# Experts' factors of q, k and v: eight experts in one product for all samples, or only each sample's two, fetched by SyncE

## The chip, the cores and the metric

The kernel runs on one core of one Trainium2 chip. The metric is the device time of one execution in microseconds (us). TensorE does the matrix products, ScalarE the activations and many copies out of PSUM, VectorE (DVE) elementwise work and reductions, GpSimd (POOL) elementwise work in SBUF, SyncE (SP) starts transfers.

## What is computed

32 samples of 114 tokens each (36 image patches, one class token, 77 text tokens), width 256, go through an embedding, one layer of causal linear attention with a residual, and one layer of softmax attention with 16 heads of 16, whose four projections are mixtures. This change touches the projections q, k and v of the second layer:

```python
pooled = hidden_states.mean(axis=1)
h = jax.nn.relu(pooled @ gw1.T + gb1)
logits = h @ gw2.T + gb2
top_vals, top_idx = jax.lax.top_k(logits, TOPK)       # 2 of 8 experts for each sample
gates = jax.nn.softmax(top_vals, axis=-1)

def _svd_moe(x, Wm, U, S, V, b, idx, gates):
    main = jnp.einsum('bsd,od->bso', x, Wm)
    Ug, Sg, Vg = (U[idx], S[idx], V[idx])             # rank 16 for each expert
    xv = jnp.einsum('bsd,bkrd->bksr', x, Vg)
    xvs = xv * Sg[:, :, None, :]
    eo = jnp.einsum('bksr,bkor->bkso', xvs, Ug)
    expert = jnp.einsum('bkso,bk->bso', eo, gates)
    return main + expert + b
```

## The kernel before

**Groups and iterations.** Four samples make a group `g` (456 token columns); groups 0 to 7 are the first layer, 8 to 15 the second ("mixture") layer over the same samples. Iteration `i` does the attention of group `i` and the projections of group `i + 1`, and it prepares group `i + 2`. The order of steps on each engine is written by hand in tables: `FIRST_ORDER` for i = 0, `LINEAR_ORDER` for 1 to 5, `MIXTURE_ORDER` for 6 to 13, two more for 14 and 15. In a table, `("XV", 2, 0)` is step XV, part 0, of group `i + 2`. Each line of a table holds one of four **blocks** of the iteration, one for each sample of the group whose attention is being done.

**Steps that matter here.**
- `XT` transposes the normalised activations; ScalarE and VectorE split them into `xnT` (rounded) and `xnT_low` (the rest), VectorE sums `pooled`.
- `G` has three parts: 0 the hidden layer of the gate; 1 the logits, whose two largest VectorE finds (`top`, `topi`); 2 the transpose of `gwide`, the gate of each expert spread over its 16 ranks, after which VectorE multiplies by the column `svals` (S) into `cT`. Between 1 and 2, GpSimd works out the gates in a chain of small instructions, with one `Exp` on ScalarE in it.
- `XV`, parts 0, 1, 2 for q, k, v: V of **all** eight experts (128 rows) times all 456 columns, six products for each part (two halves of the width, three products of upper and lower parts each); VectorE multiplies the result by `cT` into `xvs`. Where an expert was not chosen, `cT` is zero.
- `QK` (four parts) and `V` (two parts) are the projections; each ends with U (`uT_q`, `uT_k`, `uT_v`, 128 rows) times `xvs`. ScalarE writes `q_full`, `k_full` and `v_ext` from them; GpSimd makes `q_half`, `k_half`.
- `S` are the scores of a sample, `SX` its exponentials on ScalarE (two instructions, one for each half of the heads), `M` the same scores turned round, from which VectorE takes the maxima (`mtop`, two reductions, then two small copies into `mrow`), `MT` their transpose, `MX` the negative maxima spread out (`mwide`), `AV` the attention product, `TN` and `TC` transposes, `OV` and `OM` the output projection.

**The ring.** Two PSUM banks, `psA0` and `psA1`, are taken in turn by `XT`, `QK`, `V`, `MT`, `G`, `XV`, `OV` in TensorE's order. A step that takes a bank waits until the step **two turns earlier** has been read out of it. `M` and `S` share the banks `psS`: `M` starts only when both exponentials of the scores before it are done.

```python
                def fill(bank, event_, g, n):
                    if bank in occupant:
                        ev, was, m = occupant[bank]
                        ev.wait(pe, was, m)
                    occupant[bank] = (event_, g, n)
```

**SyncE** loads inputs and weights in the first 100 us and, in the second layer, stores the output of a group when its sums are complete (`res_ready`).

## Time and profile before

| | |
|---|---|
| Median of three runs | 600.74 us (599.97 to 600.87) |
| The profiled execution, its own time | 600.27 us |
| Its span (first to last instruction) | 598.0 us |
| TensorE busy | 562.7 us (94%) |
| VectorE busy | 419.5 us (70%) |
| ScalarE busy | 259.9 us (43%) |
| GpSimd busy | 241.7 us (40%) |
| Mean granted TensorE clock | 0.989 of full speed |
| Next `AV` of a new iteration starts at | 245.84 (i = 7), 283.44 (i = 8), 445.54 (i = 12), 486.82 (i = 13) |

Times inside the execution are in us from the span's start. A row of the timeline merges equal instructions; its second number runs from the first start to the last end, so rows of one engine overlap a little where the engine is pipelined.

### The profile page before, as it was taken

What the parts mean: (1) busy time and instruction counts of PE and PEld (TensorE: products, weight loads), DVE (VectorE), ACT (ScalarE), POOL (GpSimd) and SP (SyncE); (2) the same over time, 40 slices, a digit from 0 to 9 for tenths busy, and PEclk for the clock granted to TensorE, in tenths of its full rate; (3) what the DMA queues carried; (4) which work ended last, traced back from release to release, by engine and by line L of the source; (5) the groups of instructions that cost most, each with busy time, mean ns of one, the idle gap of its engine ahead of it and who ended that gap; (6) DMA issues with size and microseconds to landing.
All of it is one profiled execution on the core that took longest, in us unless ns stands there. A gap on an engine that the chain in (4) does not pass through costs nothing.

```text
span 598.0 us, 14579 instructions
## 1 busy us (share of the span) xinstructions
PE 562.7 (94%) x6022; PEld 441.5 (74%) x6022; DVE 419.5 (70%) x1045; ACT 259.9 (43%) x511; POOL 241.7 (40%) x278
## 2 busy tenths in 40 slices
...
GB/s 306 108 152 2 185 104 73 1 12 10 1 11 2 1 2 1 2 1 1 3 2 1 2 2 32 2 2 32 2 33 1 1 34 1 1 32 2 2 33 63
...
## 3 DMA queue, kind: packets, MB, share of 16 engines
...
q14 instruction: 16, 0.13, 0.1%
q10 hardware_dynamic: 50, 0.04, 0.0%
...
## 4 chain that ended last, share of the span: by engine, by line
PE 82%; DVE 12%; ACT 3%; DMA 1%; issue 1%; SPq 0%; POOL 0%; DVEq 0%
PE psA L540 38%; PE psS L596 14%; PE psO L675 9%; PE psO L540 8%; PE psN L686 4%; DVE mtop L973 3%; PE psN L696 2%; PE psS L614 2%; DVE probs L965 2%; PE psA L550 2%; PE psA L630 1%; ACT q_full L820 1%; DMA hid<-z 1%; DVE ctxt L1032 1%; DMA wraw<-in_w_proj 1%
## 5 line engine op out<-in xcount | busy, mean ns | idle before, releaser
L1252 POOL TENSOR_SCALAR q_half<-q_full,parity 128x456 f32<-128x456 f32 x62 | 88.9, 1444 | 102.5 <-ACT q_full L820 90.2
L973 DVE TENSOR_REDUCE mtop<-psS 114x8 f32<-114x912 f32 x64 | 67.9, 1102 | 10.9 <-PE psS L596 10.7
L965 DVE TENSOR_TENSOR probs<-psS,mask 114x912 f32<-114x912 f32 x64 | 67.7, 1099 | 8.3 <-PE psS L596 8.2
L854 ACT ACTIVATE avT<-psO 128x456 f32<-128x456 f32 x64 | 35.2, 551 | 70.7 <-PE psO L675 70.7
L840 ACT ACTIVATE probs<-psS 114x912 f32<-114x912 f32 x64 | 56.1, 929 | 21.1 <-PE psS L596 21.1
L596 PE MATMUL psS<-q_half,k_full 32*114 32x228 f32 x1024 | 64.2, 361 | 0.3 <-DVE k_full L958 0.3
L675 PE MATMUL psO<-probs,v_ext 114*32 114x114 f32 x2048 | 63.2, 264 | 0.0
L1252 POOL TENSOR_SCALAR k_half<-k_full,parity 128x456 f32<-128x456 f32 x32 | 45.2, 1423 | 41.3 <-ACT k_full L820 41.3
L675 PEld LDWEIGHTS psO<-probs,v_ext 114*32 114x32 f32 x2048 | 47.5, 109 | 16.1 <-issue 12.8
L596 PEld LDWEIGHTS psS<-q_half,k_full 32*114 32x114 f32 x1024 | 46.2, 172 | 6.0 <-issue 2.9
L1244 POOL TENSOR_TENSOR rstd<-ve,nhalf 114x4 f32<-114x4 f32 x16 | 16.7, 1045 | 80.7 <-DVE mneg L952 70.4
L864 ACT ACTIVATE ctx_high<-psN,cols 128x114 fp32r<-128x114 f32 x64 | 19.3, 352 | 56.7 <-PE psN L696 56.7
L686 PE MATMUL psN<-ident,avT 128*114 128x128 f32 x256 | 38.9, 274 | 2.7 <-ACT avT L854 2.7
L1030 DVE RECIPROCAL rden<-psN 114x16 f32<-114x16 f32 x32 | 8.1, 254 | 47.3 <-PE psN L686 47.3
L686 PEld LDWEIGHTS psN<-ident,avT 128*114 128x114 f32 x256 | 29.8, 134 | 10.4 <-issue 7.5
L831 ACT ACTIVATE v_ext<-psA 114x512 f32<-114x512 f32 x32 | 19.1, 596 | 41.2 <-PE psA L540 41.2
L871 ACT ACTIVATE xn<-hid,shiftn,rstd 114x256 f32<-114x256 f32 x62 | 32.1, 590 | 4.6 <-POOL shiftn L1246 4.6
L596 PE MATMUL psS<-k_half,q_full 32*114 32x228 f32 x512 | 33.3, 373 | 0.4
L540 PE MATMUL psO<-lw_o,ctxT 128*114 128x256 f32 x128 | 32.9, 380 | 0.0
L826 ACT ACTIVATE expo<-psA 128x456 f32<-128x456 f32 x32 | 17.5, 547 | 30.5 <-PE psA L540 30.5
L993 DVE TENSOR_TENSOR xnT_low<-psA,xnT 128x456 fp32r<-128x456 f32 x32 | 19.8, 628 | 14.1 <-ACT xnT L812 13.6
L1032 DVE TENSOR_TENSOR ctxt<-psN,rden 114x256 f32<-114x256 f32 x64 | 27.1, 424 | 2.2
...
## 6 DMA issues: line engine op xcount, KB each, us to landing
...
gath<-in_coeff,idx POOLq DMA_INDIRECT x20, 3.5
...
```

Of the source, the lines that this page charges most:

```text
L540: mm = nc.tensor.matmul(ps, lhsT, rhs, start=first and n == 0, stop=last and n == len(products) - 1)
L596: mm = nc.tensor.matmul(psS[0:T, r, 2 * cc * T:2 * (cc + 1) * T].rearrange("p (a t) -> p a t", a=2), full[stays][g % 2][rows, cc, cols], h ...
L675: mm = nc.tensor.matmul(psO[VW * (h % 4):VW * (h % 4 + 1), (h // 4) * T:(h // 4 + 1) * T], v_ext[g % 2][:, s, h], probs[s % 2][:, r * SLOT ...
L686: mm = nc.tensor.transpose(psN[0:T, n * 128:(n + 1) * 128], avT[:, n], ident[:])
L840: nc.scalar.activation(of_pair(probs[s % 2], p), pair(p), ACT.Exp).then_inc(probs_ready.of(g).sem, 1)
L854: nc.scalar.activation(avT[:].rearrange("p g t -> p (g t)"), psO[:, 0:GT], ACT.Copy).then_inc(avT_ready.sem, 1)
L871: nc.scalar.activation(xn[:, s], hid[:, sample(g, s)], ACT.Identity, bias=shiftn[:, s:s + 1], scale=rstd[:, s:s + 1]).then_inc(xn_ready.se ...
L965: nc.vector.tensor_tensor(of_pair(probs[s % 2], p), pair(p), mask[:].unsqueeze(1).unsqueeze(1).broadcast_to([T, 2, SLOTS, T]), ALU.mult).t ...
L973: nc.vector.tensor_reduce(mtop[s][:, 2 * p:2 * p + 2], pair(p), AX.X, ALU.max).then_inc(max_done.sem, 1)
L993: nc.vector.tensor_tensor(xnT_low[g % 2][:, kc], ps[:, 0:GT], xnT[g % 2][:, kc].bitcast(F32), ALU.subtract).then_inc(low_ready.sem, 1)
L1032: nc.vector.tensor_tensor(ctxt[:], ps[:, :, 0:HD], rden[:].unsqueeze(2).broadcast_to([T, HEADS, HD]), ALU.mult).then_inc(ctx_ready.sem, 1)
L1252: ins = nc.gpsimd.tensor_scalar(half[tensor][g % 2][:, cc, par], full[tensor][g % 2][:, cc], parity[:, par:par + 1], None, ALU.mult)
```

## The change

V of q, k and v is no longer resident for all experts. After `G` part 1, SyncE reads the eight chosen indices of a group from `topi` into a register one after another, and for each starts two transfers from HBM: `v_sel` (V of q, k, v of that expert, 128 partitions of 384 bytes) and `u_sel` (16 rows of 3084 bytes: U of q, k, v, and S). `XV` multiplies, for each sample, the 32 rows of its two experts by that sample's 114 columns of `x_plain` (GpSimd adds `xnT` and `xnT_low`), in full float32; four samples go to four strips of 32 output rows. GpSimd writes one more array at the end of its gate chain, `gown`, and TensorE transposes it beside `gwide`; VectorE makes one column of `cT` (for the output projection) and three of `w_sel` instead of four of `cT`. The upper and lower parts of V for q, k, v, their loads, splits on ScalarE and remainders on GpSimd go. The steps are put in another order in the second layer's table.

```diff
@@ the table MIXTURE_ORDER, pe
-        ("OM", -1, 1), ("TC", 0, 1), ("QK", 1, 3), ("MT", 0, 3),
-        ("AV", 0, 2), ("S", 0, 3), ("G", 2, 1), ("V", 1, 0), ("TN", 0, 2), ("OUT", 0, 1), ("M", 1, 0),
+        ("OM", -1, 1), ("TC", 0, 1), ("QK", 1, 3), ("G", 2, 1), ("MT", 0, 3),
+        ("AV", 0, 2), ("S", 0, 3), ("V", 1, 0), ("TN", 0, 2), ("OUT", 0, 1), ("M", 1, 0),
...
@@ pool
-        ("QM", 1, 0), ("QM", 1, 1), ("KM", 1, 0), ("KM", 1, 1), ("G", 2, 1), ("LN", 3), ("HB", 1),
+        ("QM", 1, 0), ("QM", 1, 1), ("KM", 1, 0), ("XP", 2), ("KM", 1, 1), ("G", 2, 1), ("LN", 3), ("HB", 1),
@@ TensorE
-                        products.append((u_w[name][:, cols], xvs[tensor][:]))
+                        products.append((u_sel[g % 2][:, tensor * D + cc * 128:tensor * D + (cc + 1) * 128], xvs[tensor][:]))
...
                     if n == 0:
-                        low_ready.wait(pe, g, KC - 1)
-                    products = []
+                        x_ready.wait(pe, g, 0)
+                        v_selected.wait(pe, g, 2 * G - 1)
                     for kc in range(KC):
-                        at = (slice(None), kc)
-                        products += split_products("vT_" + PROJ[n], at, g % 2, at, True)
-                    accumulate(ps[:, 0:GT], *products).then_inc(xv_filled.sem, 1)
+                        for s in range(G):
+                            rows = v_sel[:, 2 * s:2 * s + 2].rearrange("p i (r c) -> p (i r) c", r=R)
+                            mm = nc.tensor.matmul(ps[2 * R * s:2 * R * (s + 1), 0:T],
+                                                  rows[:, :, n * KC + kc], x_plain[:, kc, s * T:(s + 1) * T],
+                                                  start=kc == 0, stop=kc == KC - 1, skip_group_check=True)
+                    mm.then_inc(xv_filled.sem, 1)
@@ VectorE, G
+                        u_selected.wait(dve, g - 1, 2 * G - 1)
...
-                        for i in range(4):
-                            nc.vector.tensor_scalar(cT[:, i, span(g)], ps[:, 0:G], col("svals", i), None,
-                                                    ALU.mult).then_inc(cT_ready.sem, 1)
+                        nc.vector.tensor_scalar(cT[:, 3, span(g)], ps[:, 0:G], col("svals", 3), None,
+                                                ALU.mult).then_inc(cT_ready.sem, 1)
+                        u_selected.wait(dve, g, 2 * G - 1)
+                        xvs_ready.wait(dve, g - 1, 2)
+                        for i in range(3):
+                            nc.vector.tensor_scalar(w_sel[:, i], ps[:, G:2 * G], u_sel[g % 2][:, 3 * D + i:3 * D + i + 1],
+                                                    None, ALU.mult).then_inc(cT_ready.sem, 1)
@@ GpSimd
+                def XP(g):
+                    low_ready.wait(pool, g, KC - 1)
+                    xv_filled.wait(pool, g - 1, 2)
+                    nc.gpsimd.tensor_tensor(x_plain[:], xnT[g % 2][:].bitcast(F32), xnT_low[g % 2][:].bitcast(F32), ALU.add
+                                            ).then_inc(x_ready.sem, 1)
@@ SyncE
+                def select(g):
+                    top_ready.wait(sp, g, 1)
+                    xv_filled.wait(sp, g - 1, 2)
+                    v_filled.wait(sp, g - 2, 1)
+                    for s in range(G):
+                        for i in range(2):
+                            chosen = sp.value_load(topi[s:s + 1, i:i + 1], min_val=0, max_val=E - 1)
+                            at = slice((2 * s + i) * R, (2 * s + i + 1) * R)
+                            sp.dma_start(v_sel[:, 2 * s + i], A["v_sel"][chosen]).then_inc(v_selected.sem, 16)
+                            sp.dma_start(u_sel[g % 2][at], A["u_sel"][chosen]).then_inc(u_selected.sem, 16)
+
+                for g in range(NG, NG + 3):
+                    select(g)
                 for g in range(NG, LAST):
+                    if g + 3 <= LAST:
+                        select(g + 3)
                     res_ready.wait(sp, g, G - 1)
```

How the order moves, from the built programs (the names are the program's tiles, a wait in brackets is what the instruction waits for). TensorE at the end of the second block, before, from the last product of `QK` part 3 to `V` part 0:

```order
L540 MATMUL psA1<-xvs1,uT_k 128x456
L630 MATMUL psA0<-ident,mrow3 128x114 [waits mpart,h1_ready]
L675 MATMUL psO<-probs0,v_ext0 32x114 [waits probs_ready_mix,v_ready,res_ready]
...
L642 MATMUL psA1<-gw2T,h1 4x8 [waits h1_ready,full_ready_mix]
L540 MATMUL psA0<-mT_v_upper,xnT_low1 114x256 [waits xvs_ready,mwide_ready]
```

and now:

```order
L548 MATMUL psA1<-xvs1,u_sel1 128x456
L652 MATMUL psA0<-gw2T,h1 4x8 [waits h1_ready]
L640 MATMUL psA1<-ident,mrow3 128x114 [waits mpart,full_ready_mix]
L685 MATMUL psO<-probs0,v_ext0 32x114 [waits probs_ready_mix,v_ready,res_ready]
...
L548 MATMUL psA0<-mT_v_upper,xnT_low1 114x256 [waits xvs_ready,top_ready]
```

The logits (`gw2T,h1`) stand ahead of `MT` (`ident,mrow3`), so that `MT` now takes the bank of `QK` part 3 and waits for `full_ready_mix`, which is ScalarE's `k_full`.

TensorE from the gate transposes of the fourth block to the next iteration's `AV`, now (the rows of `OM` between `XV` 0 and `TC` are left out):

```order
L696 MATMUL psN<-ident,avT 114x128 [waits avT_ready,ctx_low_ready]
...
L657 MATMUL psA1<-ident,gwide 128x4 [waits gate,v_ready]
L658 MATMUL psA1<-ident,gown 128x4
L606 MATMUL psS<-k_half1,q_full1 114x228 [waits probs_ready_mix]
...
L669 MATMUL psA0<-x_plain,v_sel 32x114 [waits v_selected,x_ready,mwide_ready]
...
L706 MATMUL psN<-ident,ctxt 128x114 [waits ctx_ready]
...
L669 MATMUL psA1<-x_plain,v_sel 32x114 [waits cT_ready]
...
L640 MATMUL psA0<-ident,mrow1 128x114 [waits mpart,xvs_ready]
L669 MATMUL psA1<-x_plain,v_sel 32x114 [waits xvs_ready]
```

Before, `G` and `XV` 0 stood between `S` and `TN` (`ident,avT`), `XV` 1 and 2 followed `TC` directly, and `MT` was last. Now `XV` 0 follows `M`, `XV` 1 waits for `cT_ready`, and `XV` 2, last, waits for `xvs_ready` of `XV` 1.

VectorE in the fourth block, before:

```order
L1009 TENSOR_SCALAR cT<-psA1,cols 128x4 [waits gt_filled]
L1009 TENSOR_SCALAR cT<-psA1,cols 128x4 x3
L1016 TENSOR_TENSOR xvs0<-psA0,cT 128x456 [waits cT_ready,xv_filled]
L1030 RECIPROCAL rden<-psN 114x16 [waits tn_filled]
L1032 TENSOR_TENSOR ctxt<-psN,rden 114x256 [waits rden_ready]
L973 TENSOR_REDUCE mtop1<-psS 114x8 [waits m_filled] x2
```

and now:

```order
L1044 RECIPROCAL rden<-psN 114x16 [waits tn_filled]
L1046 TENSOR_TENSOR ctxt<-psN,rden 114x256 [waits rden_ready]
L982 TENSOR_REDUCE mtop1<-psS 114x8 [waits m_filled] x2
L986 CAST mrow1<-mtop1 114x4x4 [waits max_done]
L988 TENSOR_TENSOR mrow1<-mtop1,mrow1 114x4x4 [waits mpart]
L1018 TENSOR_SCALAR cT<-psA1,cols 128x4 [waits gt_filled]
L1023 TENSOR_SCALAR w_sel<-psA1,u_sel0 128x4 [waits xvs_ready,u_selected]
L1023 TENSOR_SCALAR w_sel<-psA1,u_sel0 128x4 x2
L1030 TENSOR_TENSOR xvs0<-psA0,w_sel 128x456 [waits cT_ready,xv_filled]
```

The gate columns and `xvs0` moved from ahead of the maxima to behind them. SyncE, for each of the eight indices of a group:

```order
L1443 TENSOR_LOAD topi
L1443 ISA x2
L1445 ISA
L1445 DMA v_sel<-in_v_sel 128x96
L1446 ISA
L1446 DMA u_sel<-in_u_sel 16x771
```

These seven instructions are new; the four named ISA work on registers (a check of the index, and the two addresses).

## Rows read from the trace of the kernel before

**Rows 1.** One stretch: us, busy us of PE, PEld, DVE, ACT, POOL, PEclk, DMA share, GB/s

```profile
446.00:487.00 41.00, 40.23 (x439) 31.75 (x431) 26.52 (x69) 18.55 (x34) 17.40 (x20) 1.00 0.04 12
```

**Rows 2.** Timeline of TensorE, fourth block of i = 12: start, us, line, operation

```profile
477.46 0.99 PE L675 MATMUL psO<-probs,v_ext 114*32 114x114 f32 x32
478.37 0.47 PE L614 MATMUL psS<-mwide,ones 32*114 32x456 f32 x4
...
479.54 0.48 PE L540 MATMUL psA<-xnT_low,vT_q_upper 128*128 128x456 f32 x1
...
480.90 0.60 PE L686 MATMUL psN<-ident,avT 128*114 128x128 f32 x4
481.55 1.04 PE L596 MATMUL psS<-k_half,q_full 32*114 32x228 f32 x16
482.52 0.37 PE L540 MATMUL psO<-mT_o_upper,ctx_low 128*114 128x256 f32 x1
...
483.81 0.45 PE L540 MATMUL psA<-xnT_low,vT_k_upper 128*128 128x456 f32 x1
...
486.82 0.99 PE L675 MATMUL psO<-probs,v_ext 114*32 114x114 f32 x32
```

**Rows 3.** Timeline of ScalarE, then VectorE, in the same fourth block

```profile
478.51 0.55 ACT L854 ACTIVATE avT<-psO 128x456 f32<-128x456 f32 x1 [0.45 <-PE psO L675]
479.65 1.75 ACT L840 ACTIVATE probs<-psS 114x912 f32<-114x912 f32 x2 [0.59 <-PE psS L596]
484.08 0.60 ACT L864 ACTIVATE ctx_high<-psN,cols 128x114 fp32r<-128x114 f32 x2 [2.67 <-PE psN L696]
...
480.11 0.61 DVE L1009 TENSOR_SCALAR cT<-psA,cols 128x4 f32<-128x4 f32 x4
...
482.62 2.12 DVE L973 TENSOR_REDUCE mtop<-psS 114x8 f32<-114x912 f32 x2 [0.26 <-PE psS L596]
...
485.08 0.42 DVE L1065 TENSOR_TENSOR hid<-psO,hid 114x256 f32<-114x256 f32 x1
...
485.90 1.33 DVE L1016 TENSOR_TENSOR xvs<-psA,cT 128x456 f32<-128x456 f32 x2
```

**Rows 4.** End of the second block of i = 12: TensorE, ScalarE, VectorE

```profile
467.36 0.26 PE L630 MATMUL psA<-ident,mrow 114*128 114x114 f32 x1
467.55 0.99 PE L675 MATMUL psO<-probs,v_ext 114*32 114x114 f32 x32
...
469.63 0.20 PE L642 MATMUL psA<-gw2T,h 65*4 65x8 f32 x2
...
467.56 0.64 ACT L820 ACTIVATE k_full<-psA,cols 128x456 f32<-128x456 f32 x1 [1.42 <-PE psA L540]
...
470.14 0.15 DVE L1005 FIND_INDEX8 topi<-top,psA 4x8 uint32<-4x8 f32 x1
```

**Rows 5.** TensorE's next fourth-block end after i = 6 and 7; VectorE in i = 6

```profile
230.79 0.63 DVE L958 SCALAR_TENSOR_TENSOR k_full<-expo,relu 128x456 f32<-128x456 f32 x1 [1.88 <-ACT relu L827]
...
245.84 0.99 PE L675 MATMUL psO<-probs,v_ext 114*32 114x114 f32 x32
...
263.63 0.99 PE L675 MATMUL psO<-probs,v_ext 114*32 114x114 f32 x32
...
283.44 0.99 PE L675 MATMUL psO<-probs,v_ext 114*32 114x114 f32 x32
```

**Rows 6.** SyncE by line: ns min/median/max of one issue; us to landing

```profile
L1370 SPq DMA_DIRECT2D hid<-z x9: 547/559/688, 20.8 to 175.5; - x9
...
DMA to landing us min/median/max: 2.6/2.7/4.4
...
DMA to landing us min/median/max: 1.7/1.7/1.7
```

**Rows 7.** Groups by line and shape: busy us, mean ns of one | idle before

```profile
L675 PEld LDWEIGHTS psO<-probs,v_ext 114*32 114x32 f32 x2048 | 47.5, 109 | 16.1 <-issue 12.8 <-DVE hid L1065 0.2
...
L540 PEld LDWEIGHTS psA<-xvs,uT_q 128*128 128x128 f32 x32 | 6.0, 188 | 0.6
```

More of the change, by code:

```diff
@@ L50 @@
 NCOLS = 22
-MIXES, RESTS = 8, 7
+MIXES, RESTS = 5, 4
+SEL = G * 2 * R
+VSEL, USEL = 3 * KC * R, 3 * D + 3
 ROWS = ("bproj", "g2", "b2", "ob")
@@ L306, in layer_event @@
             return LayerEvent(sem(f"{name}_lin"), sem(f"{name}_mix"), per_group)
-        hid, ident, upper, lower, plain, u_w = (k[n] for n in ("hid", "ident", "upper", "lower", "plain", "uT"))
+        hid, ident, upper, lower, plain, v_sel = (k[n] for n in ("hid", "ident", "upper", "lower", "plain", "v_sel"))
         wraw, wg, xvo_high, xvo_low, gwide, cT = (
@@ L324, in network @@
         two = sb("two", [128, PCH, 2])
-        wsum = sb("wsum", [128, D])
-        ybias = sb("ybias", [128, D])
-        yt = sb("yt", [128, D])
-        z = [sb(f"z{n}", [128, D]) for n in range(2)]
+        with ExitStack() as first:
+            wsum, ybias, yt, *z = (first.enter_context(nc.sbuf_tensor(name, [128, D], F32))
+                                   for name in ("wsum", "ybias", "yt", "z0", "z1"))
+        x_plain = sb("x_plain", [128, KC, GT])
+        w_sel = sb("w_sel", [128, 3, G])
+        gown = sb("gown", [G, G, 2, R])
+        sb("z_rest", [128, 5 * D - KC * GT - 3 * G - SEL])
+        u_sel = [sb(f"u_sel{p}", [SEL, USEL]) for p in range(2)]
         pstat = sb("pstat", [128, BLOCKS, 2, 6])
@@ L443, in network @@
         h1_ready, lg_filled = mixture_event("h1_ready"), mixture_event("lg_filled")
-        top_ready, gate = mixture_event("top_ready", 2), mixture_event("gate", 9)
+        top_ready, gate = mixture_event("top_ready", 2), mixture_event("gate", 10)
         gexp_ready = mixture_event("gexp_ready")
@@ L562, in QK @@
                             pe.wait_ge(lin_lower, 3)
+                        if g == NG:
+                            pe.wait_ge(w_lower, 3)
                     cols = slice(cc * 128, (cc + 1) * 128)
@@ L585, in V @@
                         if mix:
-                            products.append((xvs[2][:, cols], u_w["v"][:]))
+                            products.append((xvs[2][:, cols], u_sel[g % 2][:, 2 * D:3 * D]))
                         mm = accumulate(ps[0:T, i * D:(i + 1) * D], *products)
@@ L645, in G_ @@
                         ps = next_a(("G", g, n, 0), cT_ready, g, 3)
-                        gate.wait(pe, g, 8)
-                        nc.tensor.transpose(ps[:, 0:G], gwide[:].rearrange("p e r -> p (e r)"), ident[0:G, 0:G]
+                        gate.wait(pe, g, 9)
+                        nc.tensor.transpose(ps[:, 0:G], gwide[:].rearrange("p e r -> p (e r)"), ident[0:G, 0:G])
+                        nc.tensor.transpose(ps[:, G:2 * G], gown[:].rearrange("p s k r -> p (s k r)"), ident[0:G, 0:G]
                                             ).then_inc(gt_filled.sem, 1)
@@ L1017, in XV @@
                         xvs[n][:].rearrange("p (b t) -> p b t", b=G),
-                        ring("XV", g, n, 0)[:, 0:GT].rearrange("p (b t) -> p b t", b=G),
-                        cT[:, n, span(g)].unsqueeze(2).broadcast_to([128, G, T]), ALU.mult
+                        ring("XV", g, n, 0)[:, 0:T].unsqueeze(1).broadcast_to([128, G, T]),
+                        w_sel[:, n].unsqueeze(2).broadcast_to([128, G, T]), ALU.mult
                     ).then_inc(xvs_ready.sem, 1)
@@ L1334, in later_constants @@
                     pool.wait_ge(init_pool, 4)
-                def rests_vT():
-                    for n, w in enumerate("qkv"):
-                        weight_rest(6 + n, "vT_" + w)
                 def rests_o():
@@ L1401, in _ @@
                 mixes = 0
-                for n in ("mT_o", "vT_o") + tuple(f"{w}T_{n}" for n in "qkv" for w in "vm"):
+                for n in ("mT_o", "vT_o", "mT_q", "mT_k", "mT_v"):
                     sp.dma_start(plain[n][:], A[n]).then_inc(mix_loaded, 16)
@@ L1451, in program @@
             for name, shape in shapes.items():
+                if name == "vT" and n != "o":
+                    continue
                 k["plain"][f"{name}_{n}"], k["lower"][f"{name}_{n}"] = place_in_turn(f"{name}_{n}", shape)
@@ L1473, in program @@
             pass
-        for n in "qkv":
-            k["upper"][f"vT_{n}"] = place(f"vT_{n}_upper", [128, KC, ER], F32R)
+        k["v_sel"] = place("v_sel", [128, 2 * G, VSEL])
         k["gwide"] = place("gwide", [G, E, R])
         k["cT"] = place("cT", [128, 4, B])
-        k["xvo_low"] = place("xvo_low", [128, PCH * D - 3 * KC * ER - E * R - 4 * B], F32R)
+        k["xvo_low"] = place("xvo_low", [128, PCH * D - 2 * G * VSEL - E * R - 4 * B], F32R)
         network(nc, A, k, out)
```

36 lines of the change are left out of this document (19 added, 17 removed), and 12 rows, old and new, of tables (dve, pe).

## The prediction

> **What bounds the kernel now.** I read the table of busy time by stretch first. In an iteration of the second layer TensorE is busy 40.23 us of 41, VectorE 26.52, ScalarE 18.55, GpSimd 17.40, at the full clock (1.00, the 2.4 GHz level) [rows 1]. Taken alone, that says that work taken from TensorE is time gained. So next I read the timeline of one fourth block, because almost all the removed work is there, and looked for what would end last once it is gone. The reader should see three things. ScalarE's two exponentials end at 479.65 + 1.75 = 481.40, and `M` starts at 481.55 [rows 2, 3]: `XV` 0 (479.54 to 480.90) filled a hole that exists anyway. Behind `M`, VectorE's maxima, two copies, one addition, two `ctx_low` and the first of two `xvs` run back to back from 482.62 to 486.5, and `AV` of the next iteration follows at 486.82. TensorE and VectorE are level there: one cannot be shortened alone. The frame for all that follows is iteration 12, with `AV` to `AV` 445.54 to 486.82.
>
> **Work removed from TensorE.** The three parts of `XV` take 1.36 us each (480.90 less 479.54), 4.1 us together [rows 2]. The new ones have 8 products of 114 columns each; a float32 product is two instructions, so 16 instructions. `AV` has the same shape (128 rows, 32 output rows in four strips, 114 columns): 32 instructions from 477.46 to 478.37, 0.91 us [rows 2]. So a part costs 0.46, three 1.4, and TensorE is relieved of 2.7 us in each of eight iterations (i = 6 to 13). One more small transpose costs about 0.1. Eight times 2.6 is 21 us, if TensorE alone counted.
>
> **Fourth block, step by step.** `AV`, and `S` from 478.37, stay. `TN` may follow at 479.54, as `avT` is ready at 478.51 + 0.55 = 479.06 [rows 3]; the gate chain ends about 479 as before plus one small instruction, hidden behind `TN`. But `M` waits for 481.40, so it starts at 481.46 instead of 481.55 and issues until 482.43 (0.97, from 481.55 to 482.52) [rows 2, 3]: the 1.36 us taken out in front of `M` give back 0.09. Now VectorE. Maxima and copies take 2.46 us (482.62 to 485.08) [rows 3]: 482.53 to 484.99. Then come the four gate columns, 0.61 (row at 480.11), which stood in a quiet place before, and `xvs0`, 0.6 (half of 1.33 with overlap), likewise. Then the addition and `ctx_low`, 0.82 (485.08 to 485.90), and `xvs1` 0.63. In sum 484.99 + 0.61 + 0.6 + 0.82 + 0.63 = 487.65. The last `XV` waits for `xvs1`, since both use one bank with `MT` between; it starts at 487.7 and takes 0.46. `AV` would come at 488.16, **1.34 later** than 486.82. TensorE's saved 2.7 becomes waiting: for `cT_ready` and for `xvs1`.
>
> **Second block.** `G` 1 ahead of `MT` turns the ring: `MT` takes the bank of `QK` 3, which ScalarE reads until 467.56 + 0.64 = 468.20 [rows 4]. Before, `MT` started at 467.36 and `AV` at 467.55. Now 468.24 and 468.43: 0.88 later, of which 0.13 comes back where `G` 1 stood. **0.75.** `S` behind it needs `mwide` of `MT`, which still arrives under the 0.91 of `AV`. Together 2.1 us in each of the six iterations 8 to 13, **12.6 us**, with no transfer late. In i = 6 there is no `M`, and without fetch the block would gain about 2; in i = 7 nothing.
>
> **Work beside the path, at nothing.** `XP` is one addition of 912 elements on GpSimd, which is busy 17.40 of 41 us [rows 1]. It stands ahead of the second `k_half`, which cannot start before `k_full` at 468.20; were that not so, `M` of the third block would be late by its whole length. The splits of V (three on ScalarE, three on GpSimd) and 0.4 MB of loads vanish in the first layer: at most 1 us, taken as 0.
>
> **The fetch.** `topi` is complete 0.66 us after `G` 1 starts (469.63 to 470.14 + 0.15) [rows 4]: at 467.36 + 0.66 = 468.02; SyncE starts at 468.1. Nothing else stands in its queue then. For each of eight indices it does a register load, four register instructions, two issues. An issue takes 0.547 to 0.688 us [rows 6]; with an address from a register I take the middle, 0.62. The load is in no row. It cannot cost less than nothing; the smallest transfer lands after 1.7 us [rows 6], the other end. It is one instruction of the same queue rather than a transfer with a receipt, so I take it as the nearest row of that queue, 0.56; the four register instructions 0.06 each, an allowance. A pair: 0.56 + 0.24 + 1.24 = **2.04 us**. The last V is issued after 7 x 2.04 + 0.80 = 15.1 and lands 2.7 later [rows 6]: 17.8 after the start, U 18.4. Hence V at 485.9, U at 486.5.
>
> The Trainium skill (DMA: Bandwidth & Descriptors, Latency and other measured facts) gives a register load a floor of about 600 ns. By it a pair would be 2.08 and the total 2 to 3 us higher; no row of this kernel shows it.
>
> Without a late transfer `XV` 0 would stand at 482.43 + 0.75 = 483.2, and VectorE's gate columns at 485.7. With it: `XV` 0 485.9 to 486.34; `OM` and `TC` 1.29 (482.52 to 483.81) [rows 2] to 487.6; ScalarE's `ctx_high` starts 0.3 later and takes 0.60, to 488.5; gate columns 486.5 to 487.1, `xvs0` to 487.7, addition to 488.0, `ctx_low` 488.55 to 489.05, `xvs1` 489.68, `XV` 2 489.73 to 490.19. That is **3.37 later** than 486.82, six times: 20.2. In i = 6, the logits' maxima stand behind VectorE's `k_full`, to 231.42 [rows 5], so `topi` comes at 231.8, V at 249.7, U at 250.3; gate columns 250.9, `XV` 1 251.4, `xvs0` 251.5, `XV` 2 252.0, against 245.84 [rows 5]: **6.2 later**. There the index is found late and no maxima cover the wait. In i = 7: start at 263.63 + 0.7, V at 282.2, U at 282.8, `XV` 2 ends at 285.1 against 283.44 [rows 5]: **1.7**. Iterations 14 and 15 have no `XV`; nothing there.
>
> **Sum.** 20.2 + 6.2 + 1.7 = 28.1 us on the profiled execution's 600.27 (span 598.0 and 2.3 around it), 628.4; the runs' median is 0.5 above that execution: **629 us**. Each 0.1 us of a pair moves every `AV` by 0.7 to 0.8 in eight iterations, 6 us in all: the largest unknown.
>
> **Rivals.**
> - **TensorE's relief counts (faster).** 21 us off: 580. For it: the 40.23 of 41. Against it: `M` cannot start before 481.4, and VectorE's 5.1 us behind `M` would have to be shorter. It decides if `xvs1` is done before about 486.3 and the fetch takes under 15 us.
> - **The fetch is in time, the order costs.** With a load at nothing and 0.55 an issue, a pair is 1.1, V lands after 10.4 us. Iterations 8 to 13 cost 12.6, i = 6 about 0 and i = 7 nothing: 613. For it: no row says that a load costs anything.
> - **The fetch is long.** With a load of 1.7, a pair is 3.2 and each of the eight iterations loses about 9 more: 700. Against it: no instruction of SyncE in the trace waits for such a round trip.
> - **Slow weight loads.** V now lies with a step of 24 bytes (six floats), where every weight load in the trace is contiguous: 109 ns for 32 columns, 188 for 128 [rows 7]. If a 32-column load took as long as one of 128, and its strip's product waited, a part of `XV` would be 16 x 0.1 = 1.6 instead of 0.46. The last `XV` lies on the path (1.1) and the first delays `OM` (0.8): 15 us on top, 644. The Trainium skill (SBUF — State Buffer, Door 1: The DMA port swizzle) speaks for this, against the change: lines are 16 bytes, and an access that crosses to a new line pays a penalty. Here each of the 32 elements does. No row here shows a strided load.
>
> **Chances.** Forecast (late fetch, 618 to 655): 0.53. In time: 0.16. Long, over 655: 0.13. Slow loads: 0.07. Faster: 0.09. The rest, 0.02, is no change. Slower by over 0.2% (1.2 us, about what a measurement of this kernel can tell): 0.88, same 0.03, faster 0.09. The range leaves out the faster case and most of the long one: 605 to 665.
>
> **What would show it.** In the changed profile: `M` of the fourth block starting where ScalarE's exponentials end, with TensorE idle about 1.5 us before it; VectorE going from copies to gate columns to `xvs`; `MT` of the second block waiting for `k_full`, about 0.7; SyncE's pairs 2 us apart; TensorE or VectorE waiting for `v_sel` or `u_sel`, longest in i = 6 (some 9 us; TensorE's clock may fall there). The prediction is wrong if pairs are 1.5 us apart or 3, if an `XV` part takes over 0.7, or if `AV` comes less than 40.5 us after the last.

## The result and the profile after

The changed kernel takes **632.2 us** (627.2 to 635.3, four runs) against 600.5 (600.0 to 600.9): ratio **1.052**, interval 1.046 to 1.058. The prediction said 629, 605 to 665, slower. The profiled execution took 632.07 us with a span of 630.3, 32.3 over the 598.0 of before. The number came out nearly right; its make-up did not, as the rest of this document shows. All medians and ratios here are of runs in the fast state; contig and old_order had one slow run each, which is left out.

From the page of the profile after: busy time, and TensorE's granted clock in 40 slices.

```profile
PE 559.1 (89%) x6270; PEld 433.9 (69%) x6270; DVE 429.0 (68%) x1045; ACT 259.3 (41%) x508; POOL 260.0 (41%) x291
...
PEclk9799999999999997997998999988999989999999
```

TensorE's busy time is 3.6 us below before only, not 21, since a part of it ran at the lower clock; the mean granted clock fell from 0.989 to 0.968.

The cleanest view of the loss is the distance from the first product of `AV` of one block to that of the next, set against the same block of before. In the profiled execution the fourth block of i = 6 is 3.98 longer, i = 7 is 2.38 longer, i = 8 to 13 are 6.74, 4.02, 2.99, 5.14, 5.38 and 2.59 longer; the rest, start and end, is 0.92 shorter. Together 32.3. Iteration 13 is the quiet one: clock 1.00 and no late transfer.

Its fourth block, on TensorE: start, us, line, operation, idle time before it. It answers [rows 2]; what stood at 477.46 in i = 12 before is here at 549.92 in i = 13, 72.46 later.

```profile
549.92 0.99 PE L685 MATMUL psO<-probs,v_ext 114*32 114x114 f32 x32
550.84 0.47 PE L624 MATMUL psS<-mwide,ones 32*114 32x456 f32 x4
...
552.01 0.65 PE L696 MATMUL psN<-ident,avT 128*114 128x128 f32 x4
...
554.01 1.04 PE L606 MATMUL psS<-k_half,q_full 32*114 32x228 f32 x16 [1.14 <-ACT probs L850]
554.99 0.62 PE L669 MATMUL psA<-x_plain,v_sel 128*32 128x114 f32 x16
555.55 0.38 PE L548 MATMUL psO<-mT_o_upper,ctx_low 128*114 128x256 f32 x1
...
558.20 0.63 PE L669 MATMUL psA<-x_plain,v_sel 128*32 128x114 f32 x16 [1.14 <-DVE w_sel L1023]
558.93 0.32 PE L640 MATMUL psA<-ident,mrow 114*128 114x114 f32 x1
560.29 0.63 PE L669 MATMUL psA<-x_plain,v_sel 128*32 128x114 f32 x16 [1.04 <-DVE xvs L1030]
560.74 0.96 PE L685 MATMUL psO<-probs,v_ext 114*32 114x114 f32 x32
```

And VectorE behind `M`, which answers [rows 3]:

```profile
555.08 2.12 DVE L982 TENSOR_REDUCE mtop<-psS 114x8 f32<-114x912 f32 x2 [1.66 <-PE psS L606]
...
557.54 0.22 DVE L1018 TENSOR_SCALAR cT<-psA,cols 128x4 f32<-128x4 f32 x1
557.67 0.47 DVE L1023 TENSOR_SCALAR w_sel<-psA,u_sel 128x4 f32<-128x4 f32 x3
558.24 0.63 DVE L1030 TENSOR_TENSOR xvs<-psA,w_sel 128x456 f32<-128x456 f32 x1
558.79 0.42 DVE L1079 TENSOR_TENSOR hid<-psO,hid 114x256 f32<-114x256 f32 x1
...
559.61 0.62 DVE L1030 TENSOR_TENSOR xvs<-psA,w_sel 128x456 f32<-128x456 f32 x1
```

Take 72.46 off each start. `M` is at 481.55, to the hundredth where it was before the change; the gate columns begin at 485.08, the second `xvs` at 487.15, the last `XV` at 487.83, and `AV` follows at 488.28, where the prediction worked out 488.16. The relief of TensorE has become three waits of 1.0 to 1.1 us.

The second block, iteration 11, on VectorE, GpSimd, ScalarE and TensorE; it answers [rows 4]:

```profile
446.13 2.14 POOL L1302 TENSOR_TENSOR x_plain<-xnT,xnT_low 128x912 f32<-128x912 f32 x1
...
446.63 1.67 DVE L986 CAST mrow<-mtop 114x16 fp32r<-114x16 f32 x1
...
447.95 0.64 ACT L830 ACTIVATE k_full<-psA,cols 128x456 f32<-128x456 f32 x1 [1.42 <-PE psA L548]
...
448.65 0.30 PE L640 MATMUL psA<-ident,mrow 114*128 114x114 f32 x1 [0.62 <-ACT k_full L830]
...
449.60 0.60 DVE L993 TENSOR_TENSOR mwide<-psA,minus_slot 128x456 fp32r<-128x456 f32 x1
...
450.34 0.47 PE L624 MATMUL psS<-mwide,ones 32*114 32x456 f32 x4 [0.46 <-DVE mwide L993]
```

`MT` waits for `k_full`, as forecast. Two things were not: VectorE's small copy of `mtop` takes 1.67 us and ends together with GpSimd's `XP` (446.13 + 2.14 = 448.27), and `S` of the third block then waits 0.46 for `mwide`.

SyncE's issues in the group of i = 12, which answer [rows 6]:

```profile
499.53 0.35 SPq L1445 DMA_DIRECT2D v_sel<-in_v_sel  x1
500.07 0.32 SPq L1446 DMA_DIRECT2D u_sel<-in_u_sel  x1
501.15 0.35 SPq L1445 DMA_DIRECT2D v_sel<-in_v_sel  x1
...
504.92 1.70 SPq L1446 DMA_DIRECT2D u_sel<-in_u_sel  x1
507.38 0.35 SPq L1445 DMA_DIRECT2D v_sel<-in_v_sel  x1
```

A pair takes 1.62 us, 0.53 from V to U and 1.09 from U over the next register load to V; the transfers land after 1.8 and 1.9 us (medians). The register load has rows of its own (ns min/median/max):

```profile
L1443 SPq TENSOR_LOAD <-topi x64: 272/277/473, 231.4 to 552.4; - x64
```

So a pair is 0.28 of load, 0.35 and 0.33 of issue, and 0.66 of register instructions with the gaps between all of these. Two of 128 issues took 1.60 and 1.70. TensorE's waits for `v_sel` come to 7.5 us in four places: 6.06 in i = 6, 1.01 in i = 12, behind the issue of 1.70 shown above, and twice 0.23. The long one:

```profile
246.12 0.99 PE L669 MATMUL psA<-x_plain,v_sel 128*32 128x114 f32 x16 [6.06 <-DMA v_sel<-in_v_sel]
...
249.15 1.74 PE L685 MATMUL psO<-probs,v_ext 114*32 114x114 f32 x32
```

`AV` takes 1.74 instead of 0.99 there. The stretches around the first block of i = 11 show the same without any late transfer (us, busy us of PE, PEld, DVE, ACT, POOL, granted clock, DMA share, GB/s):

```profile
420.00:422.00 2.00, 0.94 (x17) 0.54 (x17) 1.89 (x9) 0.26 (x2) 0.00 (x0) 1.00 0.00 0
422.00:424.00 2.00, 1.15 (x24) 1.15 (x28) 1.43 (x5) 0.00 (x0) 0.00 (x0) 0.54 0.50 148
424.00:426.00 2.00, 2.00 (x40) 1.60 (x33) 0.54 (x1) 0.55 (x1) 0.00 (x0) 0.50 0.27 90
426.00:428.00 2.00, 2.00 (x21) 1.28 (x14) 0.00 (x0) 0.40 (x1) 0.00 (x0) 0.50 0.04 8
428.00:430.00 2.00, 2.00 (x9) 1.78 (x8) 0.30 (x1) 1.35 (x2) 0.00 (x0) 0.76 0.00 0
430.00:432.00 2.00, 2.00 (x11) 1.34 (x9) 1.40 (x5) 0.30 (x1) 0.00 (x0) 1.00 0.00 0
```

Behind the fourth block with its three holes TensorE is granted the 1.2 GHz level and keeps it for some 7 us; from 424 on it is busy throughout. This first block is 2.25 us longer than before. The fall is not certain: with the same holes, i = 10 and i = 13 start at 1.00. That fits the spread between runs of this kernel: the four had a clock of 0.957, 0.965, 0.968 and 0.973 and spans of 633.6, 630.6, 630.3 and 625.4.

One fall has another hole ahead of it. In i = 8 the long copy holds `MT` of the second block for 2.12 us, and the third block, 9.11 before, then runs at a clock of 0.84 and takes 10.59. This fall is not certain either: in fixed, below, the same wait is 2.08 and the third block takes 9.23 at a clock of 1.00. The wait after the change:

```profile
312.43 0.29 PE L640 MATMUL psA<-ident,mrow 114*128 114x114 f32 x1 [2.12 <-DVE mrow L988]
```

### The profile page after: what moved, and what is told of

It is laid out like the page before. It is cut to its first block, busy times and chain, and to the rows that moved or that the text cites. A ratio compares the mean times of both kernels' runs of the same rounds, so it can differ in the third digit from the quotient of the medians.

```text
span 630.3 us, 15686 instructions
## 1 busy us (share of the span) xinstructions
PE 559.1 (89%) x6270; PEld 433.9 (69%) x6270; DVE 429.0 (68%) x1045; ACT 259.3 (41%) x508; POOL 260.0 (41%) x291
## 3 DMA queue, kind: packets, MB, share of 16 engines
q1 hardware_dynamic: 20219, 23.33, 12.6%
## 4 chain that ended last, share of the span: by engine, by line
PE 66%; DVE 18%; ACT 4%; SPq 4%; issue 3%; DMA 3%; POOL 2%; DVEq 0%; ACTq 0%; POOLq 0%
PE psA L548 28%; PE psS L606 13%; PE psO L685 8%; PE psO L548 6%; DVE mtop L982 5%; PE psN L696 4%; PE psS L624 2%; PE psN L706 2%; DVE mrow L986 2%; PE psA L558 2%; ACT probs L850 2%; PE psA L669 2%; DMA xin<-in_xin 1%; DVE probs L974 1%; SPq L1443 1%
## 5 line engine op out<-in xcount | busy, mean ns | idle before, releaser
L606 PE MATMUL psS<-q_half,k_full 32*114 32x228 f32 x1024 | 67.4, 376 | 0.8 <-POOL q_half L1266 0.8
L685 PE MATMUL psO<-probs,v_ext 114*32 114x114 f32 x2048 | 67.6, 276 | 0.0
L685 PEld LDWEIGHTS psO<-probs,v_ext 114*32 114x32 f32 x2048 | 52.1, 115 | 12.6 <-issue 9.4
L606 PEld LDWEIGHTS psS<-q_half,k_full 32*114 32x114 f32 x1024 | 48.9, 183 | 7.4 <-issue 3.5
L669 PE MATMUL psA<-x_plain,v_sel 128*32 128x114 f32 x384 | 17.9, 317 | 23.0 <-DVE w_sel L1023 9.1
L669 PEld LDWEIGHTS psA<-x_plain,v_sel 128*32 128x32 f32 x384 | 11.5, 147 | 28.7 <-issue 10.6
L606 PEld LDWEIGHTS psS<-k_half,q_full 32*114 32x114 f32 x512 | 21.8, 172 | 12.4 <-ACT probs L850 7.7
```

Source lines behind the costliest of these rows:

```text
L606: mm = nc.tensor.matmul(psS[0:T, r, 2 * cc * T:2 * (cc + 1) * T].rearrange("p (a t) -> p a t", a=2), full[stays][g % 2][rows, cc, cols], h ...
L669: mm = nc.tensor.matmul(ps[2 * R * s:2 * R * (s + 1), 0:T], rows[:, :, n * KC + kc], x_plain[:, kc, s * T:(s + 1) * T], start=kc == 0, sto ...
L685: mm = nc.tensor.matmul(psO[VW * (h % 4):VW * (h % 4 + 1), (h // 4) * T:(h // 4 + 1) * T], v_ext[g % 2][:, s, h], probs[s % 2][:, r * SLOT ...
```

## The experiments

Block lengths below are from the profiled execution of each, first block to fourth, of late iterations at clock 1.00 and without a late transfer. Before they are 12.3, 9.75, 9.92, 9.36; after they are 12.11, 10.71, 10.32, 10.82. Ratios are to the kernel before, timed along. All lengths are differences of `AV` starts.

### fixed: no choice, so no late transfer

```diff
-                    top_ready.wait(sp, g, 1)
...
-                            chosen = sp.value_load(topi[s:s + 1, i:i + 1], min_val=0, max_val=E - 1)
+                            chosen = 2 * s + i
```

> The changed kernel, but SyncE takes experts 0 to 7 for the four samples of a group, in the same 16 transfers with fixed addresses, without a register load and without waiting for topi: it leaves out the choice of the experts, so its numbers are not the reference's. The fetch is then never late. Forecast's theory (the late fetch is 28.1 less the 12.6 of the order): about 616, with no further wait for v_sel or u_sel. Reading of the changed trace: the fetch was late by 6 us in the first iteration and 1 us in one more, and with the clock that falls behind these waits (1.2 and 1.7 us) it is worth 8 to 11 us: 621 to 624. Rival, the transfers cost by their traffic and not by lateness: 630 to 633.

**627.8 us**, ratio 1.047 (1.046 to 1.049). The fourth block of i = 6 falls from 3.98 over before to 2.07 under it, so the late fetch is 6.05 us there. Blocks of i = 8 to 13 keep 10.69, 10.32, 10.82, and the six iterations together are 26.1 over before instead of 26.9. The forecast's term for a late fetch in these six is refuted. The profiled execution is only 5.1 shorter than the changed kernel's: 6.05 in i = 6, 1.15 in i = 7 and 0.75 in the six, less 1.6 in i = 14, whose first block falls in clock here and not there, and 1.3 outside these. The first blocks of i = 9, 10, 11 and 13 lose 1.2 to 2.3, so falls come without any late transfer.

### filler and filler_half: products that fill two of the three holes

```diff
+                def FILL(g, n):
+                    bank = (psO[:, 0:GT], psS[:, 0, 0:GT])[n // 2]
+                    nc.tensor.matmul(bank, ident[:], avT[:].rearrange("p g t -> p (g t)"), start=True, stop=True)
@@ pe, filler_half (filler: two in each place)
-        ("AV", 0, 3), ("S", 1, 0), ("TN", 0, 3), ("G", 2, 2), ("OUT", 0, 2), ("M", 1, 1), ("XV", 2, 0),
-        ("OM", -1, 3), ("TC", 0, 3), ("XV", 2, 1), ("MT", 1, 1), ("XV", 2, 2),
+        ("AV", 0, 3), ("S", 1, 0), ("TN", 0, 3), ("G", 2, 2), ("FILL", 1, 0), ("OUT", 0, 2), ("M", 1, 1), ("XV", 2, 0),
+        ("OM", -1, 3), ("TC", 0, 3), ("XV", 2, 1), ("MT", 1, 1), ("FILL", 1, 2), ("XV", 2, 2),
```

> The changed kernel with four more products of TensorE in each iteration from the second of this layer on, of the identity and avT (456 columns, results never read): two ahead of M of the fourth block, into psO, and two ahead of the last XV, into psS. They fill stretches in which TensorE waits anyway and change nothing else. Clock theory: part of the 32 us is TensorE at a granted clock of 0.82 to 0.90 after the idle stretches of the fourth block; 0.968 of 630.3 against 0.989 of 598.0 is 13.6 us at most, of which about 4 hang on the wait for v_sel in the first iteration. Then the mean clock rises to about 0.985 and the time falls to 620 to 624. Rival, the clock falls for another reason, or the slow stretches lie where TensorE waits anyway: 630 to 634. Second rival, the added products lie on the path: each 0.1 us over the hole costs 0.7 us in all, 635 to 640.

**632.1 us**, 1.053 (1.052 to 1.055). Both theories hold at once: all six first blocks, i = 8 to 13, are as before or up to 0.2 below, and each fourth block has grown from 10.82 to 11.77, since a product takes 0.90 and two overfill a hole. Six times 0.95 pays back most of what the clock gave. The mean clock is 0.980 to 0.985 in all four runs, against 0.957 to 0.973 of the changed kernel.

> The changed kernel with one added product in each of the two holes of the fourth block instead of two (0.90 us each by the run with two, where the holes are 1.1 and 1.0). With two, every first block came back to the length of the kernel before or 0.2 below (clock 1.00) but each fourth block grew by 0.95. Clock theory: with products that just fit, the first blocks stay at full clock and the fourth blocks stay at 1.46 over: 12 us less than the changed kernel, 619 to 622. Rival, half the filling isn't enough to hold the clock, and first blocks lose 1 to 2.5 us here and there as before: 628 to 632.

**627.1 us**, 1.045 (1.042 to 1.047); the profiled execution 624.1. The fourth block stays at 10.81, and no first block of i = 9 to 13 is over before:

```profile
409.91:420.72 10.81, 9.18 (x140) 6.13 (x143) 8.72 (x27) 3.50 (x6) 5.00 (x8) 1.00 0.17 41
420.72:432.83 12.11, 11.48 (x122) 8.88 (x114) 6.98 (x17) 6.44 (x12) 3.73 (x3) 1.00 0.10 30
```

The six iterations are 17.1 over before instead of 26.9. So the holes of the fourth block set off the falls behind it. Of the 9.7 us between the two profiles 1.0 is the late transfer in i = 12, and 1.4 is the fall in the third block of i = 8: it follows the wait of 2.12 us shown above, where no filler stands, and filler had it too (1.67 over before). That leaves 7.3 for the holes of the fourth block, 6.6 of it in first blocks. The gain by the medians is 5, not 12, and the intervals of the two ratios overlap slightly. i = 7, which has the fillers too, lost 0.5, and the other three runs took 2 to 4 us longer than the profiled one at a mean clock of 0.980, 0.971 and 0.971 instead of 0.984: falls came back in them, and no profile shows where.

### xp_early, g1_first, xp_g1: the second and third block

```diff
@@ pool (xp_early, xp_g1)
-        ("QM", 1, 0), ("QM", 1, 1), ("KM", 1, 0), ("XP", 2), ("KM", 1, 1), ("G", 2, 1), ("LN", 3), ("HB", 1),
+        ("QM", 1, 0), ("QM", 1, 1), ("XP", 2), ("KM", 1, 0), ("KM", 1, 1), ("G", 2, 1), ("LN", 3), ("HB", 1),
@@ pe (g1_first, xp_g1)
-        ("OM", -1, 1), ("TC", 0, 1), ("QK", 1, 3), ("G", 2, 1), ("MT", 0, 3),
+        ("OM", -1, 1), ("TC", 0, 1), ("G", 2, 1), ("QK", 1, 3), ("MT", 0, 3),
```

> The changed kernel with G part 1 one step earlier in TensorE's order: ahead of QK 3 of the second block instead of behind it, so that MT takes the bank that G 1 held and QK 3 the other. VectorE's order stays. Order theory: MT no longer waits for k_full (0.95 a block) and S of the third block not for mwide (0.41), and topi comes 0.5 us earlier: six times 1.3 is 8 us, 624. Rival, what bounds the second block is VectorE (logits' maxima ahead of mwide) and not the ring: S still waits for mwide, MT gains nothing that lasts: 630 to 632.

**634.5 us**, 1.0575 (1.0546 to 1.0605): the opposite of what I expected. The second block grew to 11.76 and the third fell to 9.80. `MT` no longer waits for `k_full` but 1.49 for `topi`, since VectorE finds it only behind the long copy.

> The changed kernel with XP (GpSimd's addition of 912 elements into x_plain) one place earlier in GpSimd's order, behind q_half and ahead of both k_half, where GpSimd waits 3.2 us for k_full and VectorE has little to do. Theory of a block between the two engines: VectorE's CAST of mtop into mrow took 1.67 to 1.70 us in the second block of iterations 8 to 13, and ended with XP, against 0.17 elsewhere; with XP gone from there it falls to 0.2, mwide comes 1.5 us earlier, and S of the third block no longer waits 0.46 for it; MT still waits for k_full. The second block then stays about 0.8 above the kernel before, the third loses its 0.41, 628 to 630. Rival, the long CAST has another cause (a wait booked as work): CAST stays 1.7 and nothing moves.

**627.5 us**, 1.046 (1.043 to 1.048). The copy is short again, and `MT` still waits for the ring:

```profile
436.86 2.15 POOL L1302 TENSOR_TENSOR x_plain<-xnT,xnT_low 128x912 f32<-128x912 f32 x1 [0.16 <-DVE xnT_low L1002]
...
443.19 0.18 DVE L986 CAST mrow<-mtop 114x16 fp32r<-114x16 f32 x1
...
445.20 0.32 PE L640 MATMUL psA<-ident,mrow 114*128 114x114 f32 x1 [0.60 <-ACT k_full L830]
```

The second block stays at 10.69 (0.94 over before), the third falls to 9.77 (0.15 under), and the second block of i = 8, 1.97 over, falls to 0.42. So `XP` beside the copy cost 0.55 in each of i = 9 to 13 and 1.8 in i = 8: 4.5 us of the 32, and in i = 8 the fall of the clock behind it, 1.4, is gone as well. The medians differ by 4.7, but the runs of the changed kernel alone spread over 8 us and the intervals of the two ratios overlap, so the blocks are the evidence here. The Trainium skill (SBUF — State Buffer, SBUF: two separate sides) has the rule: VectorE and GpSimd share a pair of SBUF ports under an exclusive lock, held for a whole instruction, and a VectorE operation in a two-port mode waits for a GpSimd one that started first. This trace agrees: the copy takes 1.67 to 1.70 us beside `XP` and ends with it, and in xp_early 31 of 32 copies take 0.17 to 0.19. In which mode the copy runs is in no row.

> Both: XP ahead of the two k_half, and G part 1 ahead of QK 3 on TensorE. G 1 alone made the second block 1.05 longer (MT then waited 1.49 for topi, behind the long CAST). If the ring wait and the CAST are the two causes of the second block, together they bring the second and third block back to the kernel before (to within 0.2 each): six times 1.3 is 8 us, 622 to 625, and topi 0.5 to 2 us earlier. Rival, VectorE's chain of maxima, copies, sums and logits' maxima ahead of MT's bank is too long even with the short CAST: the second block stays 0.5 to 1 over, 627 to 630.

**625.8 us**, 1.042 (1.040 to 1.044). Second block 10.27, third 9.79: together 0.4 over before. The ring's wait is gone, but VectorE's logits behind its sums still hold `MT` (0.74 in i = 11).

### contig: weights without a step

```diff
-                            rows = v_sel[:, 2 * s:2 * s + 2].rearrange("p i (r c) -> p (i r) c", r=R)
+                            rows = v_sel[:, 2 * s:2 * s + 2].rearrange("p i f -> p (i f)")
...
-                                                  rows[:, :, n * KC + kc], x_plain[:, kc, s * T:(s + 1) * T],
+                                                  rows[:, (n * KC + kc) * 2 * R:(n * KC + kc + 1) * 2 * R], x_plain[:, kc, s * T:(s + 1) * T],
```

> The changed kernel with the 32 weight columns of each XV product read from 32 contiguous floats instead of with a step of 24 bytes: it multiplies other values of V, so its numbers are not the reference's. Theory of the dearer strided load: a load falls from 138 to 109 ns, an XV part from 0.55 to 0.46 us, and with one or two parts on the path the time falls by 1 to 1.5 us: 631. Rival, the 0.55 comes from the products themselves (another operand, one sample's columns out of 456) and not from the step: part 0.55, time 632.

**632.3 us**, 1.054 (1.051 to 1.057): no difference that this measurement can tell. A group of rows by line and shape, mean ns of a weight load, of contig:

```profile
L669 PEld LDWEIGHTS psA<-x_plain,v_sel 128*32 128x32 f32 x384 | 10.4, 123 | 27.8 <-issue 12.2 <-DVE w_sel L1023 8.5 <-DVE xvs L1030 7.1
```

After the change that mean is 147 (both include loads at the lower clock); the medians are 110 here and 138 after the change. An `XV` part in i = 13 takes 0.52 us (551.73 to 552.25) against 0.56 (554.99 to 555.55). So a load with the step is 28 ns longer, but a part only 0.04 us. The rest above 0.46 stays without the step; its cause is open.

### old_order: the relief alone

```diff
@@ MIXTURE_ORDER for pe, act and dve as in the kernel before; pool
-        ("QM", 1, 0), ("QM", 1, 1), ("KM", 1, 0), ("KM", 1, 1), ("G", 2, 1), ("LN", 3), ("HB", 1),
+        ("QM", 1, 0), ("QM", 1, 1), ("XP", 2), ("KM", 1, 0), ("KM", 1, 1), ("G", 2, 1), ("LN", 3), ("HB", 1),
@@ SyncE as in fixed
```

> The new XV products and gate columns in the order of steps of the kernel before (on all engines; XP ahead of both k_half), with fixed experts 0 to 7 and no register loads, so that no transfer is late; it leaves out the choice of experts. What is left is TensorE's relief of 2.4 us in each iteration, without the new order and without the fetch. The forecast's theory: the relief falls into holes, since M waits for the exponentials and AV for VectorE's chain behind M; only iteration 6, which has no M, gains 2: 597 to 601, or a little more where the clock falls. Rival, TensorE's relief counts: 2.4 in each of eight iterations, 580 to 585.

**600.4 us**, 0.999 (0.998 to 1.001). The four blocks of i = 12:

```profile
448.63:460.78 12.15, 11.52 (x116) 8.93 (x115) 7.09 (x17) 6.44 (x12) 3.73 (x3) 1.00 0.39 97
460.78:470.51 9.73, 9.73 (x106) 7.22 (x105) 6.22 (x13) 4.40 (x9) 6.92 (x5) 1.00 0.01 2
470.51:480.43 9.92, 9.92 (x119) 8.33 (x118) 5.00 (x13) 4.21 (x8) 4.30 (x8) 1.00 0.00 0
480.43:489.81 9.38, 7.05 (x136) 5.60 (x135) 8.44 (x27) 3.50 (x6) 4.99 (x8) 1.00 0.05 14
```

TensorE is busy 7.05 of the fourth block's 9.38 us, against 9.30 before, and the block is as long as it was. The rival by which TensorE's relief counts is refuted. In the profiled execution, the slowest of nine, the gain of 1.7 in i = 6 and 0.7 in i = 7 is more than given back by two falls of the clock, 2.8 and 2.7 in the first blocks of i = 8 and 9.

### dense, dense_vfirst, dense_six: the work put into the holes

```diff
@@ pe, second and fourth block
-        ("AV", 0, 1), ("S", 0, 2), ("QK", 1, 2), ("G", 2, 0), ("TN", 0, 1), ("OUT", 0, 0), ("M", 0, 3),
-        ("OM", -1, 1), ("TC", 0, 1), ("QK", 1, 3), ("G", 2, 1), ("MT", 0, 3),
+        ("AV", 0, 1), ("S", 0, 2), ("QK", 1, 2), ("G", 2, 0), ("TN", 0, 1), ("G", 2, 1), ("OUT", 0, 0), ("M", 0, 3),
+        ("OM", -1, 1), ("TC", 0, 1), ("QK", 1, 3), ("MT", 0, 3),
...
-        ("AV", 0, 3), ("S", 1, 0), ("TN", 0, 3), ("G", 2, 2), ("OUT", 0, 2), ("M", 1, 1), ("XV", 2, 0),
-        ("OM", -1, 3), ("TC", 0, 3), ("XV", 2, 1), ("MT", 1, 1), ("XV", 2, 2),
+        ("AV", 0, 3), ("S", 1, 0), ("G", 2, 2), ("XV", 2, 0), ("XV", 2, 1), ("TN", 0, 3), ("OUT", 0, 2), ("M", 1, 1),
+        ("OM", -1, 3), ("TC", 0, 3), ("XV", 2, 2), ("MT", 1, 1),
@@ dve, fourth block (second block: G 2 1 ahead of M)
+        ("SX", 1, 0), ("G", 2, 2), ("XV", 2, 0), ("XV", 2, 1), ("TN", 0, 3), ("OUT", 0, 2), ("M", 1, 1), ("OM", -1, 3),
+        ("TC", 0, 3), ("MX", 1, 1), ("XV", 2, 2),
@@ pool as in xp_early
```

> The new products and the real fetch in an order that puts them where TensorE and VectorE wait in the rows so far. XP ahead of both k_half; G part 1 in the second block behind TN (VectorE finds the two experts ahead of M's maxima), so that the fetch starts about 4 us earlier; G 2, XV 0 and XV 1 between S and TN of the fourth block, with their gate columns and xvs ahead of the maxima; XV 2 behind TC, and VectorE's mwide ahead of its xvs. MT of the fourth block then waits for its copies alone. Worked out from the rows: fourth block 8.1 instead of 10.8 (before: 9.36), second block 0.1 to 0.4 over before, third 0.1 below: about 1 less than the kernel before in each of iterations 8 to 13; iteration 6 within 1 of before; 594 to 598 at full clock. Rival, the clock falls behind denser blocks too, 1.5 to 2.5 a time: 598 to 602. Second rival, the fetch is late in the fourth block even so (V lands 13.5 after topi, the products now stand 2.5 earlier): TensorE waits for v_sel 1 to 2 in each iteration, 602 to 608.

**602.5 us**, 1.004 (1.003 to 1.006). In the profiled execution, the shortest of six, iterations 9 to 12 are 0.7 shorter than before each, but the fourth block of i = 6 is 3.76 longer.

```diff
@@ dense_vfirst: eight indices and V first, then U
                             sp.dma_start(v_sel[:, 2 * s + i], A["v_sel"][chosen]).then_inc(v_selected.sem, 16)
-                            sp.dma_start(u_sel[g % 2][at], A["u_sel"][chosen]).then_inc(u_selected.sem, 16)
+                            experts.append(chosen)
+                    for n, chosen in enumerate(experts):
+                        sp.dma_start(u_sel[g % 2][n * R:(n + 1) * R], A["u_sel"][chosen]).then_inc(u_selected.sem, 16)
```

> The same order, but SyncE issues the eight transfers of V first, each behind its register load, and the eight of U after them. From the changed trace, a step from V to U is 0.53 us and from U to the next V 1.09: the last V would be issued 7.6 instead of 11.3 us after the first, the last U at 12.4 instead of 11.9. Fetch theory: where v_sel is late (iteration 6 above all), XV 0 starts up to 3.7 earlier; U, 0.5 later, then ends the wait; 0 to 2 us less than dense. Rival: a load followed at once by another costs as much as one behind a U issue, 1.09 is the load and not U's issue, V lands hardly earlier, no difference within 0.5.

**600.8 us**, 1.001 (1.000 to 1.002): 1.7 less than dense, the fourth block of i = 6 at 2.96 over.

```diff
@@ dense_six: dense_vfirst, and in order_of
+    if i == NG - 2 and engine in ("pe", "dve"):
+        steps = MIXTURE_ORDER[engine]
+        late = [("G", 2, 2), ("XV", 2, 0), ("XV", 2, 1), ("XV", 2, 2)]
+        return [step for step in steps if step not in late] + late
```

> The dense order with V issued first, and in iteration 6 alone (the first with a fetch) G 2 and the three XV at the end of the fourth block, behind TC, so that TensorE does TN, OUT and TC while the transfers run. In dense_vfirst that block lost 2.96 us to the kernel before, with all of the rest of it behind the wait. Worked out: U lands about 244.5, gate columns to 245.2, XV 1 to 245.8, XV 2 to 246.4: block at 0.5 to 1 over before instead of 2.96, and 2 us less than dense_vfirst in all: 598 to 599, a ratio to before of 0.995 to 0.998. Rival: the longer wait at the end of the block costs the clock of the next block (1 to 2.5 us) and nothing is won: 600 to 601.

**598.1 us**, 0.9966 (0.995 to 0.998): faster than both kernels, by 0.3% and 5%. The fourth block of i = 6 is 0.18 under before. The blocks of i = 12:

```profile
445.99:458.35 12.36, 11.59 (x115) 8.97 (x115) 7.83 (x19) 6.44 (x12) 3.73 (x3) 1.00 0.13 39
458.35:468.37 10.02, 9.96 (x107) 7.37 (x106) 6.53 (x16) 4.41 (x9) 6.93 (x5) 1.00 0.04 11
468.37:478.18 9.81, 9.81 (x118) 8.24 (x117) 4.61 (x10) 4.22 (x8) 4.31 (x8) 1.00 0.28 65
478.18:486.64 8.46, 7.20 (x136) 5.59 (x135) 7.82 (x25) 3.51 (x6) 4.99 (x8) 1.00 0.04 11
```

With two `XV` parts and their VectorE work ahead of `M`, the fourth block is 8.46 instead of 9.36. Two falls of the clock, 1.6 each, are still in it (i = 7 and 9).

## Why the prediction was right, and where it was not

- **What bounds the kernel: right.** TensorE 94% busy did not mean that less of its work is less time. old_order shows it alone: 2.3 us less in the fourth block, block unchanged.
- **`XV` part 0.46 us, relief 2.7 an iteration: sizes slightly off.** A part is 0.56, 0.04 of it from the 24-byte step. The rival of slow weight loads (1.6 a part) is refuted: a load with that step takes 138 ns against 110, and the part 0.04 more. The Trainium skill (SBUF — State Buffer, Door 1: The DMA port swizzle) has a penalty for each access that crosses to a new line of 16 bytes; the trace agrees that there is one, and shows how small it is here.
- **Fourth block 1.34: right**, 1.46 measured, by the predicted order of VectorE's work; 0.1 of it is the dearer part.
- **Second block 0.75: right for the ring.** With `XP` out of the way second and third block are 0.94 - 0.15 = 0.79 over before.
- **`XP` at nothing: wrong.** I looked at what waits behind `XP` on GpSimd, not at what VectorE does at that moment. It is 0.55 in each of i = 9 to 13 and 1.8 in i = 8, 4.5 us, and a fall of the clock in i = 8, 1.4.
- **The fetch, 15.5 us of the 28.1: wrong in size.** A pair is 1.62, not 2.04, nearer to the 1.5 that the prediction named as its sign of being wrong: the load is 0.28, not 0.56, two issues 0.68, not 1.24, and only register instructions and gaps are more, 0.66 against 0.24; landing 1.8, not 2.7. Seven pairs and a landing make 3.8 us, and in i = 8 to 13 the V transfers come just in time but for 1.0 us in i = 12 and two waits of 0.2. There the rival of a fetch in time, given 0.16, had the mechanism. i = 6 was 8.2 in the forecast, from 2 gained to 6.2 lost; it is 6.05, from -2.07 to 3.98. The 2 us that i = 6 would gain without the fetch were right. i = 7 lost 2.4 instead of 1.7, with no late transfer of its own: 1.2 stays in fixed, and 1.05 is its first block at a clock of 0.89, right behind the wait of i = 6, which fixed has not. The Trainium skill (DMA: Bandwidth & Descriptors, Latency and other measured facts) has a floor of about 600 ns for a register load; the trace has 0.28 us for it, median of 64, and the measurement decides.
- **TensorE's clock: left out, the failed step.** The prediction looked for a fall only in i = 6. It counted 1.5 us of idle time ahead of `M` and two waits behind it in every iteration, and costed them by their own length. In i = 8 to 13 the falls are worth 8.7 us of 32 in the profiled execution, 7.3 behind the holes of the fourth block and 1.4 behind the one of `XP`; 1 more is in i = 7.

So in i = 8 to 13 order and `XP` make 17.1 of the 26.9 (filler_half), late V 1.0, and the clock the rest, where the prediction had 12.6 of order and 7.6 of fetch. Two terms left out stood in for one that was too large: that the number came within 3 us is luck.
